# Expert slots of a routed feed-forward in units of 64 tokens, two experts side by side in one block

## What was changed

Slots are now handed out in units of 64. A block is still 128 slots, and there are 20 blocks: 16 "whole" ones of one expert, as before; three "two" blocks whose halves belong to two experts; and one of a single unit. An expert's full pairs of units go to whole blocks, its odd unit to a half of the others, or to the first half of a whole block that is left. In a "two" block the operands change places: the 64 tokens of a half are the stationary operand and the weights stream through as the moving one, each half in 64 of TensorE's columns (a column tile), the two halves issued in turn. The hidden values then stand with tokens on partitions, so they are transposed (six transposes and three copies) before the second product, which is again in two column tiles. The single unit splits the columns of its first weights over the two column tiles instead. The number of fetches stays 23, the ring grows from four places to six, and two token buffers move to arrays that are free by then. The routing arithmetic on VectorE gets a second table (whole pairs and odd units) and a few more steps; one product of it goes to ScalarE. The diff is cut; where the old functions were replaced, only the new text is shown.

```diff
-BLK = N * 2 // P + NE - 1
+UNIT = P // 2
+NU = 2 * (N * 2 // P + NE // 2)
+BLK = NU // 2
+STEPS = [("whole", b) for b in range(15)] + [("two", 16), ("two", 17), ("two", 18), ("one", 19), ("whole", 15)]
+UNIT_OF = [u for kind, b in STEPS for u in {"whole": (2 * b + 1,), "two": (2 * b, 2 * b + 1), "one": (2 * b,)}[kind]]
+FETCHES = len(UNIT_OF)
+FETCH = [sum(2 if kind == "two" else 1 for kind, b in STEPS[:s]) for s in range(BLK)]
+STEP_OF = [s for s in range(BLK) for n in range(2 if STEPS[s][0] == "two" else 1)]
+TURNED = [sum(kind != "whole" for kind, b in STEPS[:s + 1]) for s in range(BLK)]
+LASTU = 2 * BLK - 2
 FT = 6
 UPW = 11 * P
 EW = CT * UPW + FT * D
-RING = 4
+RING = 6
+XR = 4
...
+        rows = inproj[:].rearrange("p a n -> p (a n)")[:, 512:512 + NT * D].rearrange("p (i n) -> p i n", i=NT)
+        xtok = A[:].rearrange("p a n -> p (a n)").rearrange("p (i n) -> p i n", i=NT)
...
+            for n in range(FETCHES):
+                r = n % RING
+                if n >= RING:
+                    sp.wait_ge(S["pe_y"], STEP_OF[n - RING] + 1)
+                if n == 1:
                     sp.wait_ge(ld_xin[0], 16)
-                e = sp.value_load(tab[0:1, b:b + 1], min_val=0, max_val=NE - 1)
+                e = sp.value_load(tab[0:1, n:n + 1], min_val=0, max_val=NE - 1)
                 we = a["moe"][bass.ds(e, 1), :, :].rearrange("e p n -> (e p) n")
                 sp.dma_start(ring[:, r, 0:CT * UPW], we[:, 0:CT * UPW]).then_inc(ld_ring[r], 16)
                 sp.dma_start(ring[:, r, CT * UPW:EW], we[:, CT * UPW:EW]).then_inc(ld_dn[r], 16)
...
+                done(v.tensor_scalar(quo[:, :, h], rnk[:, :, h], 1.0 / UNIT, -31.5 / UNIT, ALU.mult, ALU.add))
                 done(v.tensor_scalar(quo[:, :, h], quo[:, :, h], MAGIC, MAGIC, ALU.add, ALU.subtract))
-                done(v.scalar_tensor_tensor(pos[:, :, h], quo[:, :, h], -float(P), rnk[:, :, h], ALU.mult, ALU.add))
-                four = [P, 4, P]
+                done(v.scalar_tensor_tensor(pos[:, :, h], quo[:, :, h], -float(UNIT), rnk[:, :, h], ALU.mult, ALU.add))
+                four = [P, 4, UNIT]
                 for s in range(2):
                     done(v.tensor_tensor(posoh[:, s, h, :], iop[:].unsqueeze(1).broadcast_to(four),
...
+                full, odd = fullodd[:, 0, :], fullodd[:, 1, :]
                 dve.wait_ge(S["pe_rank"], 2)
-                done(v.tensor_scalar(nblk[:], bank(2, NE), 1.0 / P, 63.5 / P, ALU.mult, ALU.add))
-                done(v.tensor_scalar(nblk[:], nblk[:], MAGIC, MAGIC, ALU.add, ALU.subtract))
-                done(v.tensor_tensor_scan(bend[:], ones[:, 0:NE], nblk[:], 0.0, ALU.mult, ALU.add))
-                done(v.tensor_tensor(ble[:], bend[:].unsqueeze(1).broadcast_to(bb), biota[:].unsqueeze(2).broadcast_to(bb), ALU.is_le))
-                done(v.tensor_reduce(tabf[:], ble[:], X, ALU.add))
-                done(v.tensor_scalar(tab[:], tabf[:], NE - 1.0, None, ALU.min), "dve_tab")
-                done(v.tensor_tensor(bst[:], bend[:], nblk[:], ALU.subtract))
+                done(v.tensor_scalar(nunit[:], bank(2, NE), 1.0 / UNIT, 31.5 / UNIT, ALU.mult, ALU.add))
+                done(v.tensor_scalar(full, bank(2, NE), 1.0 / P, -0.5 / P, ALU.mult, ALU.add))
+                done(v.tensor_scalar(nunit[:], nunit[:], MAGIC, MAGIC, ALU.add, ALU.subtract))
+                done(v.tensor_scalar(full, full, MAGIC, MAGIC, ALU.add, ALU.subtract))
+                done(v.scalar_tensor_tensor(odd, full, -2.0, nunit[:], ALU.mult, ALU.add))
+                done(v.tensor_tensor_scan(cum[:].rearrange("p l e -> p (l e)"), again[:], fullodd[:].rearrange("p l e -> p (l e)"), 0.0,
+                                          ALU.mult, ALU.add))
+                each = [P, FETCHES, NE]
+                for l in range(2):
+                    done(v.tensor_tensor(ble[:, :, l, :], cum[:, l, :].unsqueeze(1).broadcast_to(each),
+                                         within_of[:, l, :].unsqueeze(2).broadcast_to(each), ALU.is_le))
+                done(v.tensor_reduce(tabf[:], ble[:].rearrange("p b l e -> p b (l e)"), X, ALU.add))
+                done(v.tensor_copy(tabu[:], tabf[:]))
+                done(v.tensor_scalar(tab[:], tabu[:], NE - 1, None, ALU.bitwise_and), "dve_tab")
+                done(v.scalar_tensor_tensor(etab[:, 0, :], cum[:, 0, :], 2.0, nunit[:], ALU.mult, ALU.subtract))
+                done(v.tensor_tensor(etab[:, 1, :], cum[:, 1, :], etab[:, 0, :], ALU.add))
+                done(v.scalar_tensor_tensor(etab[:, 1, :], etab[:, 1, :], LASTU + 1.0, odd, ALU.subtract, ALU.mult))
...
             def tokens_of_blocks():
 
                 each = [P, 2 * NT, NE]
-                done(v.tensor_tensor(pick[:].rearrange("p s i e -> p (s i) e"), oh[:].rearrange("p s i e -> p (s i) e"),
-                                     bst[:].unsqueeze(1).broadcast_to(each), ALU.mult))
-                done(v.tensor_reduce(blk[:], pick[:], X, ALU.add))
-                done(v.tensor_tensor(blk[:], blk[:], quo[:], ALU.add))
+                for l in range(2):
+                    done(v.tensor_tensor(pick2[:, :, l, :], oh[:].rearrange("p s i e -> p (s i) e"),
+                                         etab[:, l, :].unsqueeze(1).broadcast_to(each), ALU.mult))
+                done(v.tensor_reduce(fromtab[:], pick2[:], X, ALU.add))
+                q16 = quo[:].rearrange("p s i -> p (s i)")
+                done(v.tensor_tensor(unit[:], fromtab[:, :, 0], q16, ALU.add))
+                done(v.scalar_tensor_tensor(fromtab[:, :, 1], q16, 0.0, fromtab[:, :, 1], ALU.is_equal, ALU.mult))
+                done(v.tensor_tensor(unit[:], unit[:], fromtab[:, :, 1], ALU.subtract))
+                each = [P, 2 * NT, NU]
+                done(v.tensor_tensor(here[:], uiota[:].unsqueeze(1).broadcast_to(each), unit[:].unsqueeze(2).broadcast_to(each),
+                                     ALU.is_equal), "dve_tokv")
                 each = [P, 2 * NT, BLK]
-                done(v.tensor_tensor(here[:].rearrange("p s i b -> p (s i) b"), biota[:].unsqueeze(1).broadcast_to(each),
-                                     blk[:].rearrange("p s i -> p (s i)").unsqueeze(2).broadcast_to(each), ALU.is_equal))
-                done(v.tensor_tensor(tokv[:].rearrange("p s i v b -> p (s i) v b")[:, :, 0, :], here[:].rearrange("p s i b -> p (s i) b"),
-                                     tcol[:].rearrange("p s i -> p (s i)").unsqueeze(2).broadcast_to(each), ALU.mult))
-                done(v.tensor_scalar(tokv[:].rearrange("p s i v b -> p (s i) v b")[:, :, 1, :], here[:].rearrange("p s i b -> p (s i) b"),
-                                     pcol[:], None, ALU.mult), "dve_tokv")
+                for l in range(2):
+                    done(v.tensor_tensor(tokv[:].rearrange("p s i h v b -> p (s i) h v b")[:, :, l, 0, :], here[:, :, BLK * l:BLK * l + BLK],
+                                         tcol[:].rearrange("p s i -> p (s i)").unsqueeze(2).broadcast_to(each), ALU.mult), "dve_tokv")
                 dve.wait_ge(S["pe_ids"], 1)
...
+            def silu_block(s):
+                kind, u, w = STEPS[s][0], 3 * (s % 2), sl[s % 2]
+                if s >= 2:
+                    if STEPS[s - 2][0] == "whole":
+                        act.wait_ge(S["dve_hb"], s - 1)
+                    else:
+                        act.wait_ge(S["pe_ht"], TURNED[s - 2])
+                m = UNIT if kind == "one" else P
+                act.wait_ge(S["pe_up"], 3 * s + 1)
+                sc.activation(w[0:m, 0:512], PS[0:m, u, :], ACT.Silu).then_inc(S["act_si"], 1)
+                act.wait_ge(S["pe_up"], 3 * s + 2)
+                if kind == "two":
+                    sc.activation(w[:, 512:640], PS[:, u + 1, 0:128], ACT.Silu)
+                    sc.activation(w[:, 640:704], PS[:, u + 1, 256:320], ACT.Silu).then_inc(S["act_si"], 1)
+                else:
+                    n = 192 if kind == "one" else 256
+                    sc.activation(w[0:m, 512:512 + n], PS[0:m, u + 1, 0:n], ACT.Silu).then_inc(S["act_si"], 1)
 
...
+            def hidden_block(s):
+
+                kind, u, w = STEPS[s][0], 3 * (s % 2), sl[s % 2]
+                h = hb[s % 2]
+                if kind == "whole":
+                    if s >= 2:
+                        dve.wait_ge(S["pe_y"], s - 1)
+                    dve.wait_ge(S["act_si"], 2 * s + 2)
+                    done(v.tensor_tensor(h[:, 512:640], w[:, 512:640], PS[:, u + 1, 256:384], ALU.mult))
+                    done(v.tensor_tensor(h[0:64, 640:768], PS[64:128, u + 1, 128:256], w[0:64, 640:768], ALU.mult))
+                    dve.wait_ge(S["pe_up"], 3 * s + 3)
+                    done(v.tensor_tensor(h[:, 0:512], w[:, 0:512], bank(u + 2), ALU.mult), "dve_hb")
+                elif kind == "two":
+                    dve.wait_ge(S["act_si"], 2 * s + 2)
+                    done(v.tensor_tensor(w[:, 512:640], w[:, 512:640], PS[:, u + 1, 128:256], ALU.mult))
```

(246 more changed lines are left out.)

## What the kernel has to compute

```python
x = hidden_states.reshape(-1, D)                      # 1024 x 256
routing_weights = jax.nn.softmax(x @ w_gate.T)        # 8 experts
routing_weights, selected_experts = jax.lax.top_k(routing_weights, 2)
routing_weights = routing_weights / jnp.sum(routing_weights, axis=-1, keepdims=True)
out = jnp.zeros_like(x)
for e in range(8):
    expert_weight = jnp.sum(routing_weights * (selected_experts == e), axis=-1, keepdims=True)
    h = jax.nn.silu(x @ w1[e].T) * (x @ w3[e].T)      # 704 wide
    out = out + h @ w2[e].T * expert_weight
```

## Where the time went without the edit

| | before |
|---|---|
| median of 3 runs | 737.68 us (734.25 to 737.98) |
| profiled execution, own time | 735.4 us |
| its span | 733.6 us |
| TensorE busy | 572.9 us (78%) |
| VectorE busy | 403.4 us (55%) |
| ScalarE busy | 375.1 us (51%) |
| weight fetches of the last stage | 23 of 1,408 KB and 23 of 768 KB |
| mean granted TensorE clock | 0.887 |

### Its profile

One profiled execution on the slowest core, in us unless ns is written; L12 is line 12 of the kernel. 1 busy time (PEld: TensorE's weight loads), 2 busy tenths in 40 slices (PEclk: granted clock), 3 DMA queues, 4 the chain that ended last, 5 costly groups with the idle time before them and its releaser, 6 DMA issues.

```text
span 733.6 us, 14233 instructions
## 1 busy us (share of the span) xinstructions
PE 572.9 (78%) x5820; PEld 434.9 (59%) x5822; DVE 403.4 (55%) x586; ACT 375.1 (51%) x799; POOL 153.5 (21%) x121
## 2 busy tenths in 40 slices
PE   0176967578767766669999999987489999999990
PEld 0043645445545642445555665656389999999990
DVE  5889899679897377955745554524611111211113
ACT  6986878449876507654666555553212222222212
POOL 1000000000001028621058544300012223222210
PEclk9995588785888998898999999998579999999996
DMA  9400000000001000000000000000498888988815
GB/s 355 150 1 1 1 1 1 1 1 0 1 2 30 1 0 1 0 1 1 2 2 4 2 2 3 2 3 30 152 361 311 330 331 304 333 332 313 339 51 179
DMA packets 18480, 72.18 MB, mean 98 GB/s; under 512 B 4528, under 2 KB 9776, under 8 KB 14704
## 3 DMA queue, kind: packets, MB, share of 16 engines
q1 hardware_dynamic: 15120, 64.19, 23.9%
q0 software_dynamic: 2208, 6.03, 2.1%
q10 hardware_dynamic: 1088, 1.05, 0.4%
HBM read 66.16 MB, written 5.11 MB: 97 GB/s over the span
## 4 chain that ended last, share of the span: by engine, by line
PE 59%; DVE 22%; ACT 11%; issue 4%; DMA 2%; POOL 1%; SPq 0%; ACTq 0%; DVEq 0%; POOLq 0%
PE PS L1348 48%; DVE nmx L991 3%; DVE arena L904 3%; DVE arena L901 3%; ACT arena L591 2%; PE PS L1401 2%; PE PS L1386 1%; PE PS L1599 1%; PE PS L1417 1%; ACT arena L578 1%; DVE A L923 1%; PE PS L1464 1%; DMA arena<-ypair 1%; ACT arena L751 1%; DVE arena L1095 1%
## 5 line engine op out<-in xcount | busy, mean ns | idle before, releaser
L1348 PE MATMUL PS<-arena 128*128 128x128 f32 (+5 forms) x1682 | 194.1, 290 | 17.4 <-DVE arena L1095 10.1
L1348 PEld LDWEIGHTS PS<-arena 128*128 128x128 f32 (+3 forms) x1684 | 162.3, 170 | 43.0 <-issue 25.7
L1322 DVE TENSOR_TENSOR R<-arena,PS 128x128 f32<-128x128 f32 x23 | 6.6, 288 | 135.1 <-ACT arena L832 135.1
L591 ACT ACTIVATE arena<-PS,nmx 128x128 f32<-128x128 f32 (+1 forms) x128 | 52.2, 425 | 44.4 <-DVE nmx L991 44.4
L1401 PE MATMUL PS<-ident,arena 128*128 128x128 f32 x192 | 38.6, 357 | 32.6 <-ACT arena L578 30.5
L1348 PE MATMUL PS<-arena,R 128*128 128x256 f32 x276 | 63.5, 380 | 0.6 <-ACT arena L838 0.6
L1348 PEld LDWEIGHTS PS<-arena,R 128*128 128x128 f32 x276 | 50.6, 190 | 6.9 <-issue 0.9
L1401 PEld LDWEIGHTS PS<-ident,arena 128*128 128x128 f32 x192 | 30.2, 186 | 39.9 <-ACT arena L591 25.9
L462 POOL DMA_INDIRECT ypair<-arena,oid x23 | 22.8, 991 | 135.9 <-ACT arena L838 135.9
L372 POOL TENSOR_SCALAR arena<-ident,gcol 128x128 f32<-128x128 f32 x4 | 2.4, 603 | 233.2 <-DMA gcol<-in_gcol 233.2
L432 POOL TENSOR_TENSOR arena<-arena 128x1024 f32<-128x1024 f32 x16 | 37.8, 2369 | 40.5 <-DVE arena L1177 32.5
(11 more groups left out here) (271 smaller groups left out, 1130.1 us busy)
## 6 DMA issues: line engine op xcount, KB each, us to landing
arena<-in_moe SPq DMA_DIRECT2D x23, 1408.0 KB, 6.7
arena<-in_moe SPq DMA_DIRECT2D x23, 768.0 KB
inproj<-in_inproj SPq DMA_DIRECT2D x1, 1344.0 KB, 10.6
arena<-in_fT SPq DMA_DIRECT2D x1, 1024.0 KB, 5.1
xT<-in_xT SPq DMA_DIRECT2D x1, 1024.0 KB, 5.5
R<-in_w1T SPq DMA_DIRECT2D x1, 1024.0 KB, 7.5
R<-in_w2T SPq DMA_DIRECT2D x1, 1024.0 KB, 9.5
R<-in_w3T SPq DMA_DIRECT2D x1, 1024.0 KB, 11.6
```

What stands on the lines that cost most here:

```text
L591: sc.activation(pr[u % 2][:, j, 0:n], PS[:, 2 * (u % 2) + j // 2, (j % 2) * 256:(j % 2) * 256 + n], ACT.Exp, bias=nmx[:, u % 2, j:j + 1], ...
L1348: last = mm(dst, l, r, start=(n == 0), stop=(n == len(pairs) - 1))
```

## Forecast, written ahead of the run

TensorE was taken to set the block loop's pace: 178 us before, 16 x 7.72 + 3 x 8.4 + 7 = 156 after, 22 less; routing costs 2.5, so 19.5 us off, 718 us, range 712 to 728.

## On the chip

New time over old: 0.9757, so faster.

The changed kernel takes 718.92 us (median of 4 runs, 717.41 to 719.46) against 736.99 us (the kernel before, now 4 runs); the ratio is 0.9757 with a 95% interval of 0.9726 to 0.9789. It is faster by 18 us.

A forecast was written before the change was run, and what follows sets the result against it.

The forecast's parts named there:

- The count of columns: Block loop on TensorE: 4,352 streamed columns cost 7.50 us, in a two-expert block also, if its two column tiles overlap.
- The earlier 32-column products: Evidence for tile overlap from earlier products: 29 ns each against 122 ns whole-array, four at a time; two expected for 64-column tiles.
- The step of the sum that failed in size: Two-expert block in the loop: 7.50 us of products, 0.22 for tokens, six hidden transposes of 0.11, together 8.4 us.
- The single unit was put at about 7 us: Single-unit block: 2,944 columns in 5.1 us, about 7 us with transposes and a wait for VectorE's copies.
- the sum's 178 and 156: Block loop on TensorE: 23 x 7.72 = 178 us before, 16 x 7.72 + 3 x 8.4 + 7 = 156 after, 22 less.
- The fetches: Weights in the loop: 23 fetches of about 6 us take 138 us, fitting under 156; six places bridge two-fetch steps.
- A rival reading: Ring experiment's rival: earlier, denser fetches made the gain, so the kernel before with six places nears 719 us; no chance given.
- The routing: Slot arithmetic on the chain before the loop: more small VectorE operations and id matmuls, less halved one-hots, cost 2.5 us.
- The net: Whole kernel: 19.5 us off, 718 us; chance of faster by over 0.5% 0.91.

## Looking back

### Why the prediction held, and which of its sizes were off

**The main cause.** The kernel became 18 us faster (718.92 us against 736.99) because TensorE, which sets the pace of the block loop, has three blocks less to do, and because the blocks that hold two experts cost hardly more than one. The loop fell from 178.7 to 158.5 us, 20.2 us, and in the profiled pair all else together cost 3.8. A whole block takes 7.72 us both before and after; a two-expert block takes 8.8 us and holds half a block of each of two experts. That cheapness rests on two 64-column tiles of TensorE running side by side, which two things show. In the changed kernel itself, the second product of a two-expert block (24 records) takes 2.74 us and that of the single unit, half as much work (12 records), 2.75 us. And with the same products issued one half after the other the first product of a two-expert block went from 4.88 to 7.95 us, the loop grew by 14.3 us, and the kernel took 734.54 us, nearly all of the gain gone (a ratio to the kernel before of 0.9961, 0.9928 to 0.9993). The Trainium skill, "TensorEngine Tiling (Array Packing)", section "Key Properties" under "Tiling Modes", says that different tiles can run their weight loads and matmuls in parallel; by that rule, the trace agrees, with 2.74 us for two tiles beside 2.75 for one.

**The count of columns.** The prediction charged a product by the columns that stream through: 4,352 of them in 7.50 us for a whole block, and as many for each half of a two-expert block, so 7.50 us again if the halves overlap. This held: 4.88 us for the first product (2,816 columns) and 2.74 for the second (1,536), 7.6 us in all. The earlier 32-column products at 29 ns each beside 122 ns for whole-array ones had been a sound witness for it.

**A term mis-sized: the two-expert block.** The step of the sum that failed in size was 8.4 us for such a block; it took 8.8. The token transposes took 0.37 us there, not 0.22; the six transposes of the hidden values 0.81, not 0.66; the second product 2.74, not the 2.59 that a whole block's takes on the chain. The Trainium skill, "TensorEngine Tiling (Array Packing)", section "Key Properties" under "Tiling Modes", says that changing the tiling mode drains TensorE. The 0.15 us that each of these groups gained beside a change of shape fit that, though no run took the drain by itself.

The single unit was put at about 7 us and took 7.3: 0.37 us for the token transposes, 2.38 and 2.75 for its products (5.1 together, as said), 0.51 for its hidden transposes and 1.26 of waiting for VectorE's copies. Its transposes also split the first product of the whole block behind it, which took 5.3 us (3.32 and 1.98) in place of 4.9. So the three two-expert blocks came to 26.5 us where 25.2 were said, and the four reshaped blocks with the split product to 34.2 where 32.2 were said. These 2 us are why the loop saved 20.2 us and not 22.

The sum also left out the start of the loop. TensorE begins it at a mean granted clock of 0.63 before and 0.65 after, over the first block's first product, which takes 7.94 and 7.72 us where 4.9 is usual; from there to the end of the second block's first product and the transposes behind it are 14.1 and 13.9 us where 10.3 is usual. These 3.8 and 3.6 us are not in the sum's 178 and 156, but they are nearly the same in both kernels, so the forecast of the difference did not suffer.

**The fetches.** The prediction held that 23 fetches still fit, because transfers reach 426 GB/s when TensorE doesn't hold them back, and that six places for weights bridge the steps that use two fetches. Both held: transfers ran at 417 GB/s until the places were full, and no step of the two-expert blocks waits for weights. How much hangs on it the runs with fewer places show: with five places the changed kernel took 729.82 us, with one wait of 7.3 us; with four, as many as the kernel before has, 753.48 us, slower than before the change, with waits of 7.4, 13.0 and 7.2 us. A rival reading, that the gain came from the earlier fetches, falls: the kernel before with the six places took 735.95 us, a ratio of 0.9983 (0.9953 to 1.0013), with transfers at 412 GB/s and 7.72 us for each block as ever.

**The routing.** 2.5 us were charged for the longer slot arithmetic; it took 2.1 (22.28 us against 20.15). The forecast named nine more small operations, twice the matmuls that place the tokens, and four halved one-hot operations. The four one-hot operations fell from 0.70 to 0.44 us each, the matmuls went from 0.81 to 1.06 us in all, and ten more operations of 0.18 to 0.5 us were added.

**The net.** 718 us were forecast and 718.92 measured; as a gain, 19.5 us were forecast and 18.1 measured. Part of the closeness is luck: the loop gave 2 us less than in the sum, the routing cost 0.4 less, and the kernel before came out at 736.99 us where the forecast had subtracted from 737.68.

### What to carry to other kernels

When few rows belong to each weight matrix, make the rows the stationary operand and let the weights of two matrices stream side by side through two column tiles: two half-filled blocks then cost little more than one (here 8.8 us beside 7.72). Interleave the tiles product by product in TensorE's queue, since half after half gave back 14.3 of the loop's 20.2 us. A step that eats two fetches needs places for it ahead of time, and these are part of the change and not an extra: on their own the six places were worth nothing that could be measured (a ratio of 0.9983), and with the old four the change was a loss (1.0193).

### What the runs showed of the hardware that was not expected

- Column tiles given their work half after half still overlapped in part: 7.95 us for the first product, where 2 x 4.88 = 9.8 would be no overlap.
- A wait of 7 us costs more than itself. In a wait of 7.4 us the mean granted clock fell to 0.71, and over the group behind it, which took 6.14 us where 3.17 is usual, it was 0.52, near the lower of TensorE's two levels, 1.2 and 2.4 GHz; over the next 5.9 us it was 1.00 again. Beside three waits of 27.7 us this added 7.4 us.
- Transposes and products beside a change of tile shape took about 0.15 us more than the same ones without it: token transposes 0.37 us beside 0.22, and the first product of a two-expert block 5.04 us (3.17 and 1.87) with two changes of shape, 4.88 and 4.89 (3.02 and 1.87) with one. No run takes the change of shape by itself, so that it is the cause is not shown.
